# Four weight tiles per piece of x in the first 16 units, and the last two token chunks finished by token inside the last units

### Which function is being tuned?

```python
x = _layernorm(x + _L0_attn_ref(x, mask, weight, bias))   # x: 4 x 4096 tokens, 4096 features
x = _layernorm(x + _L0_ffn_ref(x, Wb, bias, Wr, A, Bm))

# _L0_attn_ref: one product with a block-masked weight
bm = mask.reshape(Nb, 32, Kb, 32).sum(axis=(1, 3)) > 0
out = einsum('bsk,nk->bsn', data, where(bm, weight, 0)) + bias

# _L0_ffn_ref: a dense product and a routed low-rank one (8 experts, rank 16, top 2)
topk_p, topk_i = top_k(softmax(xf @ Wr.T), 2)
lora = einsum('ter,te,eor->to', einsum('ti,eri->ter', xf, A), w, Bm) * 2.0
out = xf @ Wb.T + bias + lora
```

### What does the change do?

Four tiles are worked on in turn for each piece of x (a piece is four kt blocks of one chunk), in the first 16 units; odd groups of four units use the four PSUM banks that are otherwise for statistics and routing. The order of loads follows: both of the first two masks and weights, three pieces of x, the next two masks and weights, the rest of x. The last four units (tile 28 to 31 against chunk 3) are split into eight half units of 256 tokens. Chunks 2 and 3 are both finished by token: TensorE turns 64 groups of 128 tokens by 512 features, 32 of them (chunk 2) between the matmuls of the half units, and VectorE and ScalarE take them by turns. Their statistics are computed by token in three parts, of 4, 2 and 2 blocks of 128 tokens. All 64 stores are issued by SyncE. Some normalisations of chunk 1 move by a unit.

```diff
-    u += [(2, n, tc) for tc in (2, 3) for n in range(KT - GRP, KT)]
+    u += [(2, n, tc) for tc in (2, 3, 3) for n in range(KT - GRP, KT)]
...
-STATS_AT = (117, 125, 137, 148, 195, 212, 253)
+STATS_AT = (117, 126, 137, 148, 195, 212)
+STATS_KT = {126: 8, 212: 28}
...
+PARTS = ((0, 4), (4, 6), (6, 8))
+GROUPS = 64
+PART_AT = {254: (0, 0), 257: (24, 1)}
+
+TURN_AT = {254: ((16, 0), (24, 1), (31, 2))}
+for _u in range(255, 261):
+    _g = 3 + 5 * (_u - 255)
+    TURN_AT[_u] = tuple((3 + 6 * _k, _g + _k) for _k in range(5) if _g + _k < 32)
...
+        def bank_of(i):
+            if i < HEAD and (i // GRP) % 2:
+                return side[i % NB]
+            return pm[i % NB]
...
+        def fstage(g):
+
+            tc, k = (2, 2, 0, 3)[g // 16], g % 16
             o = (tc * KT + 2 * k) * TW
             return X[:, o:o + 2 * TW].bitcast(F32)
...
+            for n in (0, 1):
+                load_mask(n)
+                load_w(0, n)
+            for p in range(3):
                 load_x(0, p)
...
+            for n in (2, 3):
+                load_mask(n)
+                load_w(0, n)
+            for p in range(3, 8):
+                load_x(0, p)
+            for tc in (1, 2, 3):
                 for p in range(8):
                     load_x(tc, p)
...
+            for g in range(GROUPS):
+                sy.wait_ge((s_fa, s_fv)[g % 2], g // 2 + 1)
+                b, q_ = g // 8, g % 8
+                sy.dma_start(outt[b, :, q_ * TW:(q_ + 1) * TW], fstage(g)
+                             ).then_inc(s_ot[g % 16], 16)
...
+            def part_sums(j):
+
+                last = (252, 256, 260)[j]
+                t.wait_ge(s_s1, last)
+                t.wait_ge(s_s2, last)
+                lo, hi = PARTS[j]
+                for b in range(lo, hi):
+                    o = 2 * TW + b * 128
+                    t.matmul(plog[:, b:b + 1], S1[:, o:o + 128], onesf[:, 0:1],
+                             start=True, stop=True)
+                    mm = t.matmul(plog[:, 8 + b:9 + b], S2[:, o:o + 128],
+                                  onesf[:, 0:1], start=True, stop=True)
+                mm.then_inc(s_st, 1)
...
+            def turn(g):
...
+                for j in range(4):
+                    mm = t.matmul(tbank(g)[:, j * 128:(j + 1) * 128],
+                                  xt(b // 4, 4 * q_ + j)[:, o:o + 128],
+                                  ident[:, :], start=True, stop=True)
+                mm.then_inc(s_tr, 1)
...
+            for tc in range(NTC):
+                for p in range(8):
+                    t.wait_ge(s_x[tc][p], 16)
+                    for n in range(GRP):
+                        i = tc * GRP + n
+                        if p == 0:
+                            t.wait_ge(s_wm, n + 1)
+                            if bank_user(i):
+                                t.wait_ge(s_evict, bank_user(i))
+                        for kt in range(4 * p, 4 * p + 4):
+                            mm = t.matmul(
+                                bank_of(i)[:, :],
+                                wt[n][:, kt * 128:(kt + 1) * 128],
+                                xt(tc, kt), start=(kt == 0),
+                                stop=(kt == KT - 1))
+                        if p == 7:
+                            mm.then_inc(s_unit, 1)
...
+            def finish(g):
+
+                b = g // 8
+                v.wait_ge(s_nmt, 1 if b < 4 else 2 if b < 6 else 3)
+                v.wait_ge(s_tr, g + 1)
+                if 16 <= g < 32:
+                    v.wait_ge(s_ot[g % 16], 16)
+                v.tensor_scalar(fstage(g), tbank(g)[:, :], rt[:, b:b + 1],
+                                nmt[:, b:b + 1], ALU.mult, ALU.add
+                                ).then_inc(s_fv, 1)
...
-                if ph == 0 and tc == 0 and n < GRP:
-                    sum_mask(n)
-                    clear_weights(n)
+                if i == 0:
+                    for j in range(GRP):
+                        sum_mask(j)
+                        clear_weights(j)
```

More of the change, by code:

```diff
@@ L68 @@
     NORM_AT.setdefault(149 + _p // 2, []).append((3, _p))
[L69 to L72, removed]
+for _p in range(7):
+    NORM_AT.setdefault((126, 126, 126, 127, 127, 128, 128)[_p], []
+                       ).append((1, _p))
+for _p in range(11, 16):
+    NORM_AT.setdefault((129, 129, 129, 130, 130)[_p - 11], []).append((1, _p))
 POOL_SUMS = [i for i in range(117, 137) if i not in (129, 133)]
@@ L76, with span @@
 NUNITS = len(UNITS)
+HALF = TW // 2
+FIRST_HALF = range(252, 256)
+SECOND_HALF = range(256, 260)
+def span(i):
+    if i in FIRST_HALF:
+        return slice(0, HALF)
+    if i in SECOND_HALF:
+        return slice(HALF, TW)
+    return slice(0, TW)
+PARTS = ((0, 4), (4, 6), (6, 8))
[5 more added lines that the diff above has]
+    TURN_AT[_u] = tuple((3 + 6 * _k, _g + _k) for _k in range(5) if _g + _k < 32)
 def tile_no(ph, n):
@@ L102, in build_program @@
     am = dram_in("am", [128, KT * ER])
-    out = nc.dram_tensor("out", [NTC - 1, KT, 128, TW], F32,
+    out = nc.dram_tensor("out", [2, KT, 128, TW], F32,
                          kind="ExternalOutput").ap()
-    outt = nc.dram_tensor("outt", [4, 128, D], F32, kind="ExternalOutput").ap()
+    outt = nc.dram_tensor("outt", [8, 128, D], F32, kind="ExternalOutput").ap()
     rdr = nc.dram_tensor("rdr", [NTC, KT, 128, TW], BF16, kind="Internal").ap()
@@ L161, in build_program @@
         wn = sbuf("wn", [128, 4 * E], BF16)
[L162 to L165, removed]
+        mt = sbuf("mt", [128, 8], F32)
+        vt = sbuf("vt", [128, 8], F32)
+        rt = sbuf("rt", [128, 8], F32)
+        nmt = sbuf("nmt", [128, 8], F32)
         pm = [psum(f"pm{i}") for i in range(NB)]
@@ L171, in build_program, with bank_user @@
         pstB = psum("pstB")
+        HEAD = NTC * GRP
+        side = [ph_, plog, pstA, pstB]
+        def bank_of(i):
+            if i < HEAD and (i // GRP) % 2:
+                return side[i % NB]
+            return pm[i % NB]
+        def bank_user(i):
+            return max(0, i - 7) if i < HEAD + NB else i - NB + 1
         def xt(tc, kt):
@@ L223, in build_program, with tbank @@
         s_tr = sem("s_tr")
-        s_fint = sem("s_fint")
+        s_fa = sem("s_fa")
+        s_fv = sem("s_fv")
         s_nmt = sem("s_nmt")
-        s_o2 = [sem(f"s_o2_{i}") for i in range(16)]
-        s_o3 = [sem(f"s_o3_{i}") for i in range(16)]
+        s_ot = [sem(f"s_ot{i}") for i in range(16)]
         s_v = sem("s_v")
         block = st.enter_context(nc.Block())
-        tbank = [ph_] + pm
+        tside = [ph_, pstA, pstB]
+        tall = tside + pm
+        def tbank(g):
+            return tside[g % 3] if g < 32 else tall[(g - 32) % 7]
         @block.gpsimd
@@ L262, in load_x @@
                             ).then_inc(s_x[tc][p], 16)
-            load_mask(0)
-            load_w(0, 0)
-            for p in range(8):
+            for n in (0, 1):
+                load_mask(n)
+                load_w(0, n)
+            for p in range(3):
                 load_x(0, p)
[L268 to L278, removed]
+            for n in (2, 3):
[4 more added lines that the diff above has]
+            for tc in (1, 2, 3):
                 for p in range(8):
@@ L367, in _ @@
                                  ).then_inc(s_out[j % NO], 16)
[L368 to L371, removed]
             for s in s_out:
                 sy.wait_ge(s, 16 * 64 // NO)
-            for s in s_o2:
-                sy.wait_ge(s, 32)
+            for g in range(GROUPS):
[3 more added lines that the diff above has]
+                             ).then_inc(s_ot[g % 16], 16)
+            for s in s_ot:
+                sy.wait_ge(s, 16 * GROUPS // 16)
         @block.tensor
@@ L441, in lora @@
                 w = wt[tile_no(ph, n) % NW]
-                t.matmul(pm[i % NB][:, :], w[:, KT * 128:(KT + 1) * 128],
-                         g_t[:, tc * TW:(tc + 1) * TW],
+                sp = span(i)
+                t.matmul(pm[i % NB][:, 0:sp.stop - sp.start],
+                         w[:, KT * 128:(KT + 1) * 128],
+                         g_t[:, tc * TW + sp.start:tc * TW + sp.stop],
                          start=False, stop=True).then_inc(s_unit, 1)
+            def part_sums(j):
[10 more added lines that the diff above has]
+                mm.then_inc(s_st, 1)
@@ new lines, in turn @@
+            def turn(g):
+                b, q_ = g // 8, g % 8
+                if g < 3:
+                    if g == 0:
+                        t.wait_ge(s_fin, 64)
+                        t.wait_ge(s_evict, 252)
+                    last = None
+                elif g < 32:
+                    last = g - 3
+                elif g < 35:
+                    last = (30, 31, 29)[g - 32]
+                elif g < 39:
+                    t.wait_ge(s_evict, 257 + g - 35)
+                    last = None
+                else:
+                    last = g - 7
+                if g == 32:
+                    t.wait_ge(s_evict, 256)
```

(166 more changed lines are left out.)

1 line of the change is left out of this document (removed).

### What did one profiled run look like?

One profiled execution on the slowest core, in us unless ns is written; L12 is line 12 of the kernel. 1 busy time (PEld: TensorE's weight loads), 2 busy tenths in 40 slices (PEclk: granted clock), 3 DMA queues, 4 the chain that ended last, 5 costly groups with the idle time before them and its releaser, 6 DMA issues.

```text
span 2008.9 us, 25169 instructions; the slowest of 8 cores (2004.3 to 2008.9 us)
## 1 busy us (share of the span) xinstructions
PE 1883.6 (94%) x8796; PEld 853.8 (43%) x8796; DVE 1019.6 (51%) x1355; ACT 207.8 (10%) x327; POOL 145.8 (7%) x234
## 2 busy tenths in 40 slices
PE   2379999999999999999899999999999999999993
PEld 0134444444444444444344444444444444444441
DVE  1324555555555455667755875323325666622355
ACT  0001000100000010011101110001001010000014
POOL 1200000000000000003211000000000000000000
PEclk8689999999999999999999999999999999999995
DMA  9998988888878888899647444444546868844319
GB/s 152 180 187 126 133 110 112 124 121 114 107 108 119 122 122 107 130 159 213 127 140 141 93 94 95 81 78 84 106 92 144 194 148 195 177 88 81 70 53 283
DMA packets 125549, 256.68 MB, mean 128 GB/s; under 512 B 18544, under 2 KB 84336, under 8 KB 113008
## 3 DMA queue, kind: packets, MB, share of 16 engines
q0 software_dynamic: 27936, 154.22, 45.4%
q1 hardware_dynamic: 65232, 67.29, 19.8%
q10 hardware_dynamic: 32256, 33.57, 5.3%
HBM read 333.71 MB, written 58.72 MB: 195 GB/s over the span
## 4 chain that ended last, share of the span: by engine, by line
PE 91%; DMA 4%; DVE 1%; ACT 1%; issue 1%; ACTq 1%; POOL 0%; SPq 0%; DVEq 0%; POOLq 0%
PE pm L466 87%; DMA X<-xk 2%; PE pm L442 1%; PE ph L407 1%; DMA wt<-w 1%; ACT X L818 1%; DMA ovB<-X 1%; ACTq L822 1%; DVE bs L532 0%; PE pstA L391 0%; PE plog L413 0%; PE pstB L393 0%; DVE X L620 0%; POOL X L261 0%; DVE tmp L616 0%
## 5 line engine op out<-in xcount | busy, mean ns | idle before, releaser
L466 PE MATMUL pm<-X,wt 128*128 128x512 bf16 x8192 | 1806.3, 381 | 80.7 <-DVE wt L547 46.9
L466 PEld LDWEIGHTS pm<-X,wt 128*128 128x128 bf16 x8192 | 802.9, 98 | 1061.9 <-issue 108.5
L570 DVE SCALAR_TENSOR_TENSOR stg<-pm,bat,ovB 128x512 bf16<-128x512 f32 x128 | 96.1, 751 | 401.0 <-PE pm L466 349.6
L799 ACT ACTIVATE sq<-stg 128x512 f32<-128x512 bf16 x192 | 120.9, 630 | 1261.3 <-DVE stg L570 887.3
L593 DVE TENSOR_TENSOR S<-S,sq 128x512 f32<-128x512 f32 x230 | 159.2, 692 | 22.5 <-issue 3.1
L532 DVE TENSOR_REDUCE bs<-ovA 128x2 f32<-128x2048 bf16 x64 | 143.4, 2278 | 13.9 <-DMA ovA<-mask 13.7
L574 DVE SCALAR_TENSOR_TENSOR X<-pm,bft,X 128x512 bf16<-128x512 f32 x64 | 48.1, 751 | 185.1 <-PE pm L442 184.2
L574 DVE SCALAR_TENSOR_TENSOR stg<-pm,bft,X 128x512 bf16<-128x512 f32 x64 | 47.9, 750 | 173.8 <-PE pm L442 166.2
L585 DVE TENSOR_TENSOR S<-S,stg 128x512 f32<-128x512 f32 x168 | 116.3, 693 | 29.7 <-DVE stg L570 19.4
L257 POOL DMA_DIRECT2D wt<-wb x64 | 34.1, 533 | 812.8 <-PE pm L442 783.2
L246 POOL DMA_DIRECT2D ovA<-mask x64 | 34.0, 531 | 717.0 <-DVE bs L532 716.1
(11 more groups left out here) (67 smaller groups left out, 278.3 us busy)
## 6 DMA issues: line engine op xcount, KB each, us to landing
wt<-wb POOLq DMA_DIRECT2D x64, 1056.0 KB, 9.8
ovA<-mask POOLq DMA_DIRECT2D x64, 512.0 KB, 9.2
wt<-w POOLq DMA_DIRECT2D x32, 1024.0 KB, 14.8
X<-xk POOLq DMA_DIRECT2D x32, 512.0 KB, 39.0
ovB<-X SPq DMA_DIRECT2D x512, 32.0 KB, 7.1
rdr<-stg ACTq DMA_DIRECT2D x128, 128.0 KB, 8.0
X<-rdr SPq DMA_DIRECT2D x32, 512.0 KB, 10.3
out<-ovA SPq DMA_DIRECT2D x64, 256.0 KB, 6.3
```

The source lines that it names most:

```text
L466: mm = t.matmul(bank[:, :], w[:, kt * 128:(kt + 1) * 128], xt(tc, kt), start=(kt == 0), stop=(ph == 0 and kt == KT - 1))
L570: v.scalar_tensor_tensor(dst, bank[:, :], bat[:, n:n + 1], xres[i % NXR], ALU.add, ALU.add).then_inc(s_evict, 1)
L799: sc.activation(sq[i % NSQ][:, :], src, AF.Square).then_inc(s_sq, 1)
```

### How long did it take before?

| what | value |
|---|---|
| median of 3 runs | 2008.03 us (2005.29 to 2008.81) |
| the profiled execution: its time, its span | 2010.38 us, 2008.9 us |
| spans of the 8 cores | 2004.3 to 2008.9 us |
| granted TensorE clock, mean of each core | 0.969 to 0.979 |
| TensorE busy | 1883.6 us (94%) |
| VectorE busy | 1019.6 us (51%) |
| chain that ended last, by engine | PE 91%, DMA 4%, DVE 1%, ACT 1% |
| TensorE waiting before its main matmuls (L466), 0 to 210 us | for a cleared weight tile 46.9 us in 3 waits, for pieces of x 33.8 us in 8 waits |
| per-token statistics of chunk 3, from the first small VectorE operation to the last | 1957.29 to 1959.13 us |
| DMA issues | wt<-w 1024 KB each, X<-xk 512 KB each, ovA<-mask 512 KB each, out<-ovA 256 KB each |

### What was predicted before the run?

The prediction took TensorE to bound the kernel except at its two ends, with loads holding up the head and stores bounding the tail. It summed 2008 - 19 (head) - 15 (tail) = 1974 us, range 1964 to 1990.

### What happened to the run time?

The kernel now needs 1.5% less time.

| | before | after |
|---|---|---|
| median | 2008.42 us (2005.29 to 2009.77, 4 runs) | 1977.15 us (1974.99 to 1977.86, 4 runs) |
| ratio | | 0.9845, 95% interval 0.9828 to 0.9862 |
| span of the profiled execution | 2008.9 us | 1976.1 us |
| TensorE busy | 1883.6 us (94%) | 1875.1 us (95%) |
| unit 17 starts (before: VectorE evicts unit 16) | 205.6 us | 191.0 us |

The account below looks back on a forecast made before the run.

Parts of the forecast that it names:

- 19 us from the head: First 16 units: weights and masks loaded early let the head end near 185 instead of 204 us, 19 us gained.
- 15 us from the tail: Last units, bound by stores: earlier stores let the kernel end near 1993 instead of 2009 us, 15 us gained.
- x would no longer be waited for: Head, after the weights: each 0.5 MB piece takes 3.0 us to arrive and 3.4 us to use, so TensorE should not wait.
- Cleared near 65 us: Head: four masks, four weight tiles and three pieces of x, 9.5 MB at about 170 GB/s, come first; cleared near 65 us.
- about 9 us: End of the head: four slots come free together, so TensorE waits about 9 us for the fifth tile.
- the first start: Head, start of the 504 matmuls: 2 us added to their 108 us for the lower clock.
- The forecast of 204 us for the kernel before: Head of the kernel before: from 112.9 us TensorE runs unbroken at 6.8 us a unit, ending near 204 us.
- The middle, where TensorE does not wait, should keep its time.: Between head and tail: TensorE does not wait there, so no time is gained or lost.
- 240 GB/s between the half units: Tail: from near 1930 until about 1962 us, 32 turned groups of 0.26 MB feed the stores at some 240 GB/s.
- The 12 us of transposes: Tail: turning the groups between half units costs TensorE 12 us, off the path.
- The rival, TensorE at half clock over pieces of x that come unevenly,: Head: TensorE pauses at each piece, head ends near 290 us, kernel about 2075 us; slower by over 0.2% given 0.03.

### Why was the prediction right on the whole, and wrong in its parts?

Forecast were 1974 us in a range of 1964 to 1990, and 1977.15 was measured. The total holds; the split does not, and that the total holds is in part luck: head and tail gave 11 us less than forecast, and 10 us that it had not forecast came from the middle. It was forecast as 19 us from the head, 15 us from the tail and nothing between; the traces of the slowest cores give 11, 12 and 10 us.

**The main cause.** The 31 us come from three places, parted by the start of unit 253 in the traces. With the change of the first 16 units alone it starts at 1911.0 us instead of 1922.1: the head gives 11 us. With the rescheduled statistics as well it starts at 1900.9: the middle gives 10 us. From there to the end it takes 75.2 us instead of 86.8: the tail gives 12 us. These are the slowest cores; by the medians of the eight cores unit 253 starts at 1921.1, 1909.2 and 1901.0 us, and the tail takes 73.6 us instead of 85.7: 12, 8 and 12 us. Run times agree: the head alone has a ratio of 0.9942 (12 us), the full change with the middle put back takes 1986.04 instead of 1977.15 us (9 us, or 7 us by the ratios), and 11 to 12 us are left.

**Head: the weights first is the cause, not four tiles per piece.** That all four tiles would be cleared near 65 us, that x would no longer be waited for then, and that the fifth tile would be, came out (69 us, no wait for x, 11.5 us of waiting). But the prediction treated order of loads and interleaving as one thing. They are not: with the loads in the new order and TensorE going unit by unit the kernel took 1972.25 us, not slower than the full change, and with the interleaving on the old order of loads 2016.47 us, slower than the kernel before. (Both clear all four weight tiles ahead and use the side banks; what these do alone was not tried.) The interleaving does gain 11 us over going unit by unit by the end of unit 16 (179.5 against 190.3 us). It gives them back at once, since all four slots come free together: the fifth tile is waited for, 11.5 us, and then TensorE runs at half clock, about 3 us more. Against the kernel before, unit 17 starts 14.6 us earlier. Only 5.6 us of that are less waiting; the other 9 us are almost all matmuls that no longer run at half clock between waits (115.9 us outside the waits instead of 124.9).

**The head's size: forecast 19 us, measured 11.** "Cleared near 65 us" was 69 (4 us; of these, 2.7 us are in the sum itself, which took the eight loads of 1024 KB and the three of 512 KB for 9.5 MB, where in the megabytes of its rate of 170 GB/s they are 10.0); "about 9 us" for the fifth tile was 11.5 (2.5 us); and the step that left the half clock out behind that wait missed about 3 us (0.50 from 192 to 196 us, a mean of 0.78 from 196 to 198), though the prediction had counted it at the first start. The forecast of 204 us for the kernel before was 205.6.

**The step that failed: "The middle, where TensorE does not wait, should keep its time."** TensorE's main matmuls did not wait, but its statistics matmuls did, 5.4 and 1.8 us for VectorE, and in the two stretches of 5 us in which the first wait ends and TensorE goes on (960 to 970 us) the clock was at 0.59 and 0.73. Taking the statistics of chunk 1 at block 8 of unit 126 instead of block 16 of unit 125, with its normalisations, and those of its second layer 12 blocks later in unit 212, takes the waits away but for 0.3 us. With these places alone put back the kernel took 1986.04 us and unit 253 started 9.8 us later. The 7.2 us of waits had become 10 us with the clock. The waits listed ahead of the prediction are those of the main matmuls in the first 210 us; it took them for all there are, although its change moves the statistics of the middle.

**Tail: right in kind, 3 us too large.** The prediction had stores begin half a unit after unit 253 starts, go on at 240 GB/s between the half units, and then run at the full rate. They begin 8.5 us after the start of unit 253 instead of 14.4 (forecast 8). With chunk 2's turns put behind the last half unit, the first store came 24.9 us later and the kernel took 16.8 us more (1993.96 us), so the early stores are the cause, not the faster finishing. The rate held too: the stretches of 5 us from 1910 to 1940 us add up to 7.2 MB, and the first 8.4 MB are stored near 1944 us, 244 GB/s from the first store on. What failed is the sum: at 240 GB/s 8.4 MB take 35 us, and the prediction wrote 32 (1930 to 1962). So half of the bytes are stored 43 us after unit 253 starts and not 40, and those are the 3 us. In that time the stores are not yet bound by the DMA engines (a share of 0.80 from 1920 to 1940 us) but by the turned groups that feed them, unevenly: 193 GB/s from 1925 to 1930 us, where VectorE takes the statistics of the next part first and the turns wait 1.3 us, and 288 GB/s at best. The 12 us of transposes are smaller: the eight half units end 8.6 us later with the turns between them than without, that wait of 1.3 us included.

**The rival, TensorE at half clock over pieces of x that come unevenly,** did not occur: from 69 us to the end of unit 16 there is no wait, since 16 matmuls (3.4 us) take longer than a piece of x to arrive (about 3 us). It is the interleaving that put this on the right side: going unit by unit, with 4 matmuls a piece, TensorE waited eight times for x up to 83 us and did the matmuls between at the lower clock's pace (four in 1.86 us). The price of this rival, from its own terms, is 2079 us and not 2075 (the head ends at 290 instead of 204 us, less 15 us in the tail).

Two things stay open. The kernel that goes unit by unit is 5 us faster, of which unit 253 accounts for 3.5 us on the slowest cores and 4.5 us by the medians of eight (1896.5 against 1901.0 us). Its tail, which has the same instructions, is shorter as well (70.3 to 72.5 us on its eight cores against 72.5 to 75.2); no run tells why. And whether 16 interleaved units with the fifth tile loaded sooner would keep the 11 us was not tried.

### What carries over to other kernels?

When loads bound the start, first ask which bytes let the most work begin: a stationary operand that every later piece needs goes ahead of pieces that only add work for one of its users. Working several tiles per piece makes them end together, and with as many slots as tiles the next load has nothing to hide behind; price that wait, and the half clock after it, along with the gain. List what an engine waits for over the whole span before writing that a stretch keeps its time: two waits, 7.2 us in all, in 1600 us of full slices were worth 8 to 10 us here. And count what short bursts between waits cost: here fewer matmuls at half clock gave more (9 us) than less waiting (5.6 us).

### What was not expected of the hardware?

- A wait of 5.4 us of TensorE in the middle of the kernel was enough to bring the granted clock from 1.00 to a mean of 0.59 and 0.73 in the two stretches of 5 us in which it ends and TensorE goes on: two statistics matmuls took 2.05 us there instead of 1.10 us, and of the 10 us that the middle gained 7.2 are waits. A wait of 1.8 us left it at 1.00, and the same two matmuls at 1.10 us.
- The granted clock of a stretch did not always tell the pace at a start. In the kernel that goes unit by unit it is given as 1.00 from 83 to 87 us, yet the 512-column matmuls there start 0.427 us apart and only from 88.9 us on 0.216 us. So the mean clock of a core (0.995 in that trace, 0.983 in that of the full change) is no measure of the time that the lower clock cost.
- Stores from one issuing queue were about as fast as from two: the kernel before stored 287 GB/s from 1960 to 1980 us with SyncE and ScalarE both issuing (342 GB/s in its best stretch of 5 us, 1990 to 1995 us), and with SyncE alone the kernel after stored 299 GB/s from 1940 to 1960 us, that with the late turns 310 and 321 GB/s. The Trainium skill, "DMA: Bandwidth & Descriptors", section "Issuing engines are not separate DMA queues", says that DMAs of different issuing engines end up on the same 16 DMA engines; the trace agrees, with a share of 1.00 to 1.07 in each of these stretches.
